# Edge counts of a graph layer by strips of 32 targets, with 320-wide one-hots and transposes

**Trace summary.** One profiled execution on the slowest core, in us unless ns is written; L12 is line 12 of the kernel. 1 busy time (PEld: TensorE's weight loads), 2 busy tenths in 40 slices (PEclk: granted clock), 3 DMA queues, 4 the chain that ended last, 5 costly groups with the idle time before them and its releaser, 6 DMA issues.

```text
span 782.3 us, 12607 instructions
## 1 busy us (share of the span) xinstructions
PE 609.0 (78%) x3974; PEld 331.4 (42%) x3975; DVE 563.1 (72%) x1285; ACT 230.1 (29%) x317; POOL 257.9 (33%) x199
## 2 busy tenths in 40 slices
PE   1578999999999999996587499696789593959700
PEld 0234544444445454443373266354455441525300
DVE  7989999999995689999965638383747473451377
ACT  6411111111114224333442324242333332311080
POOL 6622222111220027678545504233342424030212
PEclk9999999999999999999598799898989896988955
DMA  6870000000001623433652927666675849250579
GB/s 227 315 282 1 1 0 0 0 0 0 0 1 43 262 102 135 146 128 134 189 183 88 278 107 185 222 173 233 144 264 127 279 105 324 85 84 3 109 250 258
DMA packets 35175, 106.98 MB, mean 137 GB/s; under 512 B 8961, under 2 KB 9374, under 8 KB 35102
## 3 DMA queue, kind: packets, MB, share of 16 engines
q1 hardware_dynamic: 25054, 74.38, 25.8%
q0 software_dynamic: 8896, 27.38, 15.5%
q10 hardware_dynamic: 1152, 4.19, 1.9%
HBM read 72.27 MB, written 33.67 MB: 135 GB/s over the span
## 4 chain that ended last, share of the span: by engine, by line
PE 52%; DVE 23%; DMA 10%; issue 9%; POOL 2%; DVEq 1%; ACT 1%; POOLq 1%; SPq 0%; ACTq 0%
PE ps L1398 12%; PE ps L1603 5%; DMA counts<-x_rows,ids 5%; PE ps L1604 5%; PE ps L1605 5%; PE ps L1433 4%; PE ps L1434 4%; PE ps L1435 4%; PE ps L1583 3%; PE ps L1584 3%; PE ps L1585 3%; PE ps L1565 2%; DVE last_ends L1134 2%; DMA stage<-wst_in 2%; DVE wbuf L1047 2%
## 5 line engine op out<-in xcount | busy, mean ns | idle before, releaser
L969 DVE TENSOR_SCALAR wbuf<-early,src_f 128x1250 f16<-128x1250 f16 (+1 forms) x172 | 112.2, 653 | 7.6 <-issue 7.2
L1398 PE MATMUL ps<-wbuf 128*128 128x512 f16 x516 | 103.1, 355 | 15.9 <-DVE wbuf L970 15.8
L547 POOL DMA_INDIRECT acc_rows<-work,ids_out x24 | 47.6, 1982 | 205.9 <-DVE work L1263 205.9
L432 POOL TENSOR_TENSOR work<-work 128x1024 f16<-128x1024 f32 x19 | 40.4, 2128 | 216.6 <-ACT work L678 150.6
L1583 PE MATMUL ps<-counts,wbuf 128*128 128x296 f16 (+4 forms) x256 | 76.7, 305 | 40.0 <-issue 39.2
L1221 DVE SCALAR_TENSOR_TENSOR wbuf<-stage,wbuf 128x1024 f16<-128x1024 f32 x56 | 67.1, 1218 | 14.9 <-ACT wbuf L769 14.8
L1398 PEld LDWEIGHTS ps<-wbuf 128*128 128x128 f16 x516 | 47.2, 101 | 71.7 <-DVE wbuf L970 35.1
L1584 PE MATMUL ps<-counts,wbuf 128*128 128x296 f16 (+4 forms) x256 | 76.6, 305 | 0.6 <-issue 0.6
L1603 PE MATMUL ps<-wbuf,counts 128*128 128x512 f16 x192 | 76.9, 401 | 0.0
L1604 PE MATMUL ps<-wbuf,counts 128*128 128x512 f16 x192 | 76.7, 400 | 0.0
L1585 PE MATMUL ps<-counts,wbuf 128*128 128x296 f16 (+4 forms) x256 | 76.3, 303 | 0.0
(11 more groups left out here) (270 smaller groups left out, 1102.1 us busy)
## 6 DMA issues: line engine op xcount, KB each, us to landing
stage<-wst_in SPq DMA_DIRECT2D x72, 512.0 KB, 6.5
t<-x_in SPq DMA_DIRECT2D x2, 4096.0 KB, 14.9
acc_rows<-work SPq DMA_DIRECT2D x10, 512.0 KB, 3.4
x_rows<-work SPq DMA_DIRECT2D x10, 512.0 KB, 2.6
wbuf<-b_in ACTq DMA_DIRECT2D x8, 512.0 KB, 7.3
wbuf<-acc_rows SPq DMA_DIRECT2D x8, 512.0 KB, 7.5
out_dram<-t SPq DMA_DIRECT2D x4, 512.0 KB, 11.5
out_dram<-wbuf SPq DMA_DIRECT2D x4, 512.0 KB, 7.1
```

What stands on the lines that cost most here:

```text
L969: v.tensor_scalar(onehots[:, u * OHW:u * OHW + w], iota16[:, 0:w], src_f[:, ds(k, 1)], None, ALU.is_equal)
L1398: ins = mm(count_ps[:, lo:lo + w], onehots[:, u * OHW + NP:(u + 1) * OHW], onehots[:, u * OHW + lo:u * OHW + lo + w], start=start, stop=Fa ...
```

**Starting point.**

- median of three runs: 785.33 us (781.92 to 785.43)
- the profiled execution: 783.95 us, its span 782.3 us
- mean granted TensorE clock: 0.909 of full speed
- TensorE busy: 609.0 us (78%)
- VectorE busy: 563.1 us (72%)
- ScalarE busy: 230.1 us (29%)
- GpSimd busy: 257.9 us (33%)

**Reference program.**

```python
def reference(x, src, dst, L0_gnn_W, L0_gnn_b, ...):
    def _L0_gnn_ref(x, edge_index, W, b):
        ei = edges and one self loop for each node
        row, col = (ei[0], ei[1])
        h = jnp.einsum('nd,od->no', x, W) + b                       # 1250 x 1024
        deg = jnp.zeros((num_nodes,), dtype=h.dtype).at[row].add(1.0)
        deg_inv_sqrt = deg ** (-0.5)
        norm = deg_inv_sqrt[row] * deg_inv_sqrt[col]
        return jax.ops.segment_sum(norm[:, None] * h[col], row, num_segments=num_nodes)
    x = x + _L0_gnn_ref(_layernorm(x, axis=-1), jnp.stack([src, dst]), L0_gnn_W, L0_gnn_b)
    x = x + _L0_ffn_ref(_layernorm(x, axis=-1)[None], ...)          # top 2 of 8 experts
    return x
```

**Patch.** The counts are made by 40 strips (windows) of 32 targets. A pair of one-hots is now 128 wide (source modulo 128) and 320 wide (a key of source tile and target within the strip; the compare adds the strip's offset to an iota first). A strip takes five tiles of edges in straight code and a loop of two for what is left, in a ring of 16 buffers. Its product has sources modulo 128 on the partitions; ScalarE copies it out, and TensorE turns each block by ten float32 transposes into the old layout. The loop over the tiles is unrolled: two steps count two blocks each, six steps one block each, with the linear layer in quarters between the strips. GpSimd has no work left in stage 1: VectorE makes the low parts of weights and rows and writes the 8-bit remainders itself, layernorm statistics are taken in four groups, the linear layer is evicted by ScalarE, and its bias is added by a matmul. Four rows of `x` tiles instead of two are reloaded early. The core of the diff:

```diff
-RING = 9
-MAIN = 2 * RING - 1
+NW = 4 * NT
+WD = P // 4
+WK = NT * WD
+MAIN = 5
+RING = 16
 EXTRA = 2
 ETP = ET + MAIN + EXTRA
 NSTEP = -(-(ET - MAIN) // EXTRA)
-SPLIT = 1024
-OHW = NP + P
+SPLIT = 4096
+OHW = P + WK
+COUNT_GROUPS = (0, 1, 2, 3), (4, 5, 6, 7), (8, 9)
+NG = len(COUNT_GROUPS)
+STEP_BLOCKS = (0, 1), (2, 3), (4,), (5,), (6,), (7,), (8,), (9,)
+NORM_GROUPS = (0,), (1,), (2, 3, 4, 5), (6, 7, 8, 9)
+QUARTERS = 4
+AGAIN = 4
...
-        count_ps = ps[:, 0:NP]
+        count_ps = [bank(0), bank(1)]
+        raw_ps = [bank(2)[:, 0:WK], bank(7)[:, 0:WK]]
...
-            for q in range(PIECES):
-                split_lo(q, w_hi, w_lo)
-                if q == 1:
-                    xs_lo(0)
-            xs_lo(1)
-            count_lo_8_copy(0)
-            with pool.Fori(1, NT - 1) as m:
-                xs_lo(m + 1)
-                count_lo_8_copy(m)
-            count_lo_8_copy(NT - 1)
...
+            def raw_out(w):
+                m, j = w // 4, w % 4
+                act.wait_ge(raw_done, w + 1)
+                a.activation(raw_counts[m % 2].rearrange("p (h d) -> p h d", d=P)[:, :, j * WD:(j + 1) * WD],
+                             raw_ps[w % 2].rearrange("p (h d) -> p h d", d=WD), ACT.Copy).then_inc(raw_read, 1)
+
             def count_hi(m):
-                act.wait_ge(count_done, m + 1)
-                settle(act)
-                a.activation(ct_hi[:, ds(m * NP, NP)], count_ps, ACT.Copy).then_inc(count_hi_read, 1)
+                for g, his in enumerate(COUNT_GROUPS):
+                    q, at = NG * m + g, m * NP + his[0] * P
+                    act.wait_ge(count_done, q + 1)
+                    a.activation(ct_hi[:, at:at + len(his) * P], count_ps[q % 2][:, 0:len(his) * P], ACT.Copy
+                                 ).then_inc(count_hi_read, 1)
 
...
+            def h_out(m, lin_ps=lin_ps):
+                act.wait_ge(lin_done, m + 1)
+                a.activation(t[:, m * D:(m + 1) * D], lin_ps, ACT.Copy, scale=1.0 / WSCALE).then_inc(lin_read, 1)
...
+            def norm_stats(n):
+                for r in NORM_GROUPS[n]:
+                    for h in range(2):
+                        step.did(v.bn_stats(stats5[:, r, 6 * h:6 * h + 6], t[:, r * D + h * HALF:r * D + (h + 1) * HALF]))
+                step.wait()
+                for r in NORM_GROUPS[n]:
+                    step.did(v.bn_aggr(mv5[:, r, :], stats5[:, r, :]))
+                step.wait()
...
+            def xs_lo(m):
+                dve.wait_ge(xs_hi_done, m + 1)
+                v.tensor_tensor(xs[:, D:], xn, xs[:, 0:D], ALU.subtract).then_inc(xs_done, 1)
+
+            def weight_lo(q):
+                s, cs = q % STAGES, slice(q * D, (q + 1) * D)
+                dve.wait_ge(w_hi_done, q + 1)
+                v.scalar_tensor_tensor(w_lo[:, cs], stage[:, s * D:(s + 1) * D], WSCALE, w_hi[:, cs],
+                                       ALU.mult, ALU.subtract).then_inc(w_lo_done, 1)
...
+            step.did(v.tensor_scalar(key[:, 0:ET], dst_i[:], float(NT), None, ALU.mult))
+            step.did(v.tensor_scalar(src_i[:], src_i[:], P - 1, None, ALU.bitwise_and))
+            step.did(v.tensor_scalar(dst_i[:], dst_i[:], WD - 1, None, ALU.bitwise_and))
+            step.wait()
+            step.did(v.tensor_copy(src_lo[:, 0:ET], src_i[:]))
+            step.link(v.scalar_tensor_tensor(key[:, 0:ET], dst_i[:], -float(NT - 1), key[:, 0:ET], ALU.mult, ALU.add))
+            step.link(v.tensor_tensor(src_f, src_f, src_lo[:, 0:ET], ALU.subtract))
+            step.did(v.scalar_tensor_tensor(key[:, 0:ET], src_f, WD / P, key[:, 0:ET], ALU.mult, ALU.add))
...
-            def onehot_pair(m, k, u, n, w=N):
-
-                dve.wait_ge(onehot_used, n + 1)
-                v.tensor_scalar(onehots[:, u * OHW:u * OHW + w], iota16[:, 0:w], src_f[:, ds(k, 1)], None, ALU.is_equal)
-                v.tensor_scalar(onehots[:, u * OHW + NP:(u + 1) * OHW], iota16[:, ds(m * P, P)], dst_f[:, ds(k, 1)],
-                                None, ALU.is_equal).then_inc(onehot_done, 1)
-
-            def edge_onehots(m):
-                first = dve.value_load(ranges[0:1, 0, ds(m, 1)], min_val=0, max_val=ET - 1)
-                steps = dve.value_load(ranges[0:1, 1, ds(m, 1)], min_val=0, max_val=SPLIT ** 2 - 1)
+            def onehot_pair(w, k, slot):
+                at = slot * OHW
+                v.tensor_scalar(onehots[:, at:at + P], iota16[:, 0:P], src_lo[:, ds(k, 1)], None, ALU.is_equal)
+                return v.tensor_scalar(onehots[:, at + P:at + OHW], iota16, float(w * WK), key[:, ds(k, 1)],
+                                       ALU.add, ALU.is_equal)
+
+            def window_onehots(w):
+                first = dve.value_load(ranges[0:1, w:w + 1], min_val=0, max_val=ET - 1)
+                steps = dve.value_load(ranges[0:1, NW + w:NW + w + 1], min_val=0, max_val=SPLIT ** 2 - 1)
                 s0, s1 = steps // SPLIT, steps % SPLIT
                 for u in range(MAIN):
-                    onehot_pair(m, first + u, u % RING, m * MAIN + s0 * EXTRA + u, N if u else NP)
+                    n = w * MAIN + u
+                    if n >= RING:
+                        dve.wait_ge(onehot_used, n - RING + 1)
+                    onehot_pair(w, first + u, n % RING).then_inc(onehot_done, 1)
                 with dve.If(s1 > s0):
                     with dve.Fori(s0, s1) as i:
                         k = dve.snap(first + MAIN + (i - s0) * EXTRA).with_bounds(min_val=0, max_val=ETP - EXTRA)
                         for u in range(EXTRA):
 
-                            onehot_pair(m, k + u, RING + u, m * MAIN + i * EXTRA + (MAIN + u + RING - 1 - EXTRA))
+                            dve.wait_ge(extra_used, i * EXTRA + (u + 1))
+                            onehot_pair(w, k + u, RING + u).then_inc(extra_done, 1)
 
             def count_lo(m):
-                dve.wait_ge(count_hi_read, m + 1)
-                dve.wait_ge(count_lo_done, m)
-
-                v.tensor_tensor(ct_lo_16[:], count_ps, ct_hi[:, ds(m * NP, NP)], ALU.subtract).then_inc(count_lo_read, 1)
+                for g, his in enumerate(COUNT_GROUPS):
+                    q, cs = NG * m + g, slice(m * NP + his[0] * P, m * NP + (his[-1] + 1) * P)
+                    dve.wait_ge(count_hi_read, q + 1)
+                    v.tensor_tensor(ct_lo[:, cs], count_ps[q % 2][:, 0:len(his) * P], ct_hi[:, cs],
+                                    ALU.subtract, saturate=False).then_inc(count_lo_read, 1)
 
             def xt_lo(m):
+                at = m % 2 * 2 * D
                 dve.wait_ge(xt_hi_done, m + 1)
-                v.tensor_tensor(xt[:, ds((m % 2) * 2 * D + D, D)], xt_ps, xt[:, ds((m % 2) * 2 * D, D)],
-                                ALU.subtract).then_inc(xt_lo_done, 1)
-
-            def h_copy(m, lin_ps=lin_ps):
-                dve.wait_ge(lin_done, m + 1)
-                for n in range(2):
-                    ins = v.scalar_tensor_tensor(t[:, ds(m * D + n * HALF, HALF)], lin_ps[:, n * HALF:(n + 1) * HALF],
-                                                 1.0 / WSCALE, b_row[:, n * HALF:(n + 1) * HALF], ALU.mult, ALU.add)
-                ins.then_inc(lin_read, 1)
+                v.tensor_tensor(xt[:, at + D:at + 2 * D], xt_ps, xt[:, at:at + D], ALU.subtract).then_inc(xt_lo_done, 1)
 
             dve.wait_ge(consts_done, EDGE_CONSTS)
-            dve.sem_inc(onehot_used, RING - 1)
-            edge_onehots(0)
+            dve.sem_inc(extra_used, EXTRA)
+            for q in range(3):
+                weight_lo(q)
+            window_onehots(0)
+            xt_lo(0)
+            for q in range(3, 5):
+                weight_lo(q)
             dve.wait_ge(x1_in, 16)
-            layernorm_a(1)
-            xt_lo(0)
-            count_lo(0)
-            layernorm_b(1)
-            edge_onehots(1)
-            dve.wait_ge(b_in, 16)
-            dve.wait_ge(xrest_in, 16)
-            base = step.k
-            LINKS1 = 8
-            with dve.Fori(1, NT - 1) as m:
-                step.enter((m - 1) * LINKS1 + base)
-                layernorm_a(m + 1)
-                count_lo(m)
-                layernorm_b(m + 1)
-                xt_lo(m)
-                edge_onehots(m + 1)
-                h_copy(m - 1)
-                assert step.k == LINKS1
-            step.enter((NT - 2) * LINKS1 + base)
+            norm_stats(1)
+            norms = 2
+            for m, blocks in enumerate(STEP_BLOCKS):
+                windows = [4 * k + j for k in blocks for j in range(4)]
+                if m:
+                    window_onehots(windows[0])
+                else:
+                    norm_rstd(1)
+                if norms < len(NORM_GROUPS) and m + 1 == NORM_GROUPS[norms][0]:
+                    dve.wait_ge(xrest_in, 16)
+                    norm_stats(norms)
+                    window_onehots(windows[1])
+                    norm_rstd(norms)
+                    xn_of(m + 1)
+                    norms += 1
+                else:
+                    xn_of(m + 1)
```

(245 more changed lines are left out.)

165 lines of the change are left out of this document (93 added, 72 removed).

**Forecast.** Stage 1 was taken as bound by TensorE and VectorE, both full. First steps to 98 us, six of 17.5 to 203, 28 more to 231 instead of about 258, save about 27 us: 758 us, range 738 to 773.

**Outcome.** Slower: a run takes 1.5% more time than it did.

The changed kernel takes 793.91 us (791.82 to 797.23) against 784.25 us; the ratio is 1.0151, 95% interval 1.0108 to 1.0193: 1.5% slower, where 758 us was forecast. The profiled execution has a span of 791.8 us against 782.3.

What follows compares the result with a forecast made beforehand.

Steps and rivals of the forecast that it cites:

- The pair of one-hots falls from 0.62 to 0.37 us: Stage 1, VectorE: narrowing to a 320-wide compare of 0.21 us cuts a pair from 0.62 to 0.37 us.
- The rival forecast: Stage 1: two-operation compare loses the fast rate, pair 0.7 us, VectorE holds every step, about 790 us; chance of slower 0.09.
- A steady step takes about 17.5 us, held by TensorE: Stage 1, one block per step: about 17.5 us on TensorE and 16 on VectorE, where TensorE took 21.0.
- The first two steps end at 98 us, by 80 us of VectorE's work: Stage 1 start, four blocks: 16 strips at 2.3 us, weight remainders, all layernorm statistics and evictions fill VectorE from 18 to 98 us.
- Six steps of 17.5 us follow: Rest of stage 1's block steps: six steps of 17.5 us lead from 98 to 203 us.
- The degrees and two linear layers take 28 us: End of stage 1: degrees and the two last linear layers take 28 us, to 231, against about 258 in the old kernel.
- Nothing later changes: After stage 1: everything stays as it was, so the about 27 us saved there are the whole gain.

Runs made afterwards that it cites:

- the late bias: Against the changed kernel, TensorE adds both halves of tile 0's bias at the end of its linear layer; 776.87 us, ratio 0.9930 to the old kernel.

**Why the prediction was wrong.**

The main cause of the loss is one new wait. The linear layer of the first tile now adds its bias by a matmul, half of it in the middle of the layer; the row it needs comes by a 2 KB transfer that was issued behind fourteen others and landed at 55.7 us. TensorE, whose next work stands behind that matmul, waited 19.3 us for it, and VectorE, its ring full, 13.6 us. The prediction put this wait at nothing. With the same matmul asked for later, and nothing else changed, the kernel took 776.9 us instead of 793.9, 0.7% faster than the old one (784.3 and 782.1 us beside the two); with the transfer moved ahead in the list, and TensorE's order as it was, it took 783.5 us and the wait 8.8.

Point by point, the steps dated by ScalarE's copies of the linear layers out of PSUM:

- *The pair of one-hots falls from 0.62 to 0.37 us.* Right: 0.37 us. The rival forecast, that the two-operation compare loses the fast rate and brings 790 us, did not come true; the loss of the same size has another cause.
- *A steady step takes about 17.5 us, held by TensorE.* Right: 17.9 to 18.8 us in five of the six, and the plain step stayed 17.87 us when VectorE's strips were relieved of their loads and branches. VectorE, forecast at 16 us, was busy only 10.7 to 14.2 us in these five, beside its idle time at loads and branches.
- *The first two steps end at 98 us, by 80 us of VectorE's work.* This is the step that failed: they ended at 120.4 us. 16.1 us of the 22 is the wait for the bias; the prediction spoke of the bias matmul's columns and of the bias add that leaves VectorE, and never asked by which way and when the row arrives. With the wait taken away they end at 104.3 us. The 6 us left fit VectorE's work, by estimate: a strip was priced at 2.3 us and costs 3.0, since loads and branches take 1.1 us of it and not 0.5, which is 11 us for 16 strips; the statistics of four tiles, 4.8 us, that were priced here fell into a later step. With the late bias, the second of the two steps took 43.0 us, and 31.0 with the loads and branches left out; that variant also left out the strips' extra pairs, two of them in this step, about 1.2 us on VectorE.
- *Six steps of 17.5 us follow.* They took 118.6 us instead of 105, because one of them took 28.0 us. The prediction had put all statistics into the first two steps; VectorE's run for tiles 6 to 9 stands in the fourth of these six. With the late bias and the statistics of three tiles left out in this step and of three in the second, this step took 22.8 us and the kernel 771.1. Taking the statistics one tile at a time gave nothing (795.6 us): the steps became 18 to 24 us, so the work moved, and it grew by the short operations repeated for each tile.
- *The degrees and two linear layers take 28 us.* 31.6 us, from 239.0 to 270.6.
- *Nothing later changes.* Nearly: stage 1 ends 12.9 us later and the span is 9.5 us longer. The aggregation does not regain any of it: its last addition comes 13.3 us later (380.70 against 367.45 us). The 3.4 us are regained in the experts; why stays open, and the old kernel's own runs range from 781.9 to 785.4 us.

The terms add up: 16.1 us of wait, 6.3 in the first steps, 13.6 in the six and 3.6 behind them make the 39.6 us by which the last linear layer comes later than the forecast 231 us. Even without the wait, stage 1 gains only 3 us on the old kernel (254.5 against 257.8 us), since the two-block steps and the step with the statistics take back most of what the plain steps save, 3.1 us each.

The waits also cost clock. TensorE's granted clock was 1.00 throughout the old stage from 80 to 260 us; in the changed kernel it was 0.53 from 40 to 60 us, around the wait, and 0.66 to 0.74 in the stretches from 80 to 120 and from 180 to 200 us, where TensorE waited for strips. After such an idle time matmuls of 512 columns started 0.43 us apart, and 0.22 at full rate (TensorE, changed kernel), the two levels of 1.2 and 2.4 GHz:

```profile
90.44 0.63 PE L1540 MATMUL ps<-wbuf 128*128 128x512 f16 x1
90.87 0.63 PE L1541 MATMUL ps<-wbuf 128*128 128x512 f16 x1
...
98.38 0.38 PE L1540 MATMUL ps<-wbuf 128*128 128x512 f16 x1
98.59 0.38 PE L1541 MATMUL ps<-wbuf 128*128 128x512 f16 x1
```

The Trainium skill, "TensorE: Matmul & The Clock Gate", section "What's actually happening", says that the throttled state is the default and that activity releases it; these rows agree. In the step of 28.0 us TensorE was busy 21.8 us with 107 matmuls at a clock of 0.76; in a plain step 107 matmuls took 16.8 us at 1.00. How much of the step's length this makes up was not measured by itself.

**What to carry to other kernels.**

When a change moves a small term (a bias, a scale) to another engine, write down by which transfer its operand comes, what is issued before it, and which engine waits for it first: a 2 KB row cost 17 us because it stood last but one in a list and was asked for early. Price a finer split by what stands between the pieces, loads and branches included, from a row of the kernel. And look up in which step each one-off piece of work falls; spreading it over the steps won nothing here (795.6 against 793.9 us), since each step that took a share grew and short operations were repeated.

**What the hardware showed that was not expected.**

- A transfer of 2 KB took 7.3 us from issue to landing behind large stores, and 8.8 us when it was issued at 36.7 us behind 512 KB weight pieces and a 4 MB load. The Trainium skill, "DMA: Bandwidth & Descriptors", section "Queues, rings and completion order", says that each DMA engine takes a queue's descriptors in ring order; both times fit that, and no run here shows the order itself. Whether another engine's queue brings the row sooner was not tried.
- VectorE stood idle about 1.1 us before a strip's first compare. With the register loads and branches left out, the compares of successive strips followed each other without a gap, 1.87 us a strip in place of 2.98. The old kernel, with one such set of loads for a whole block, shows 0.3 us of idle, once in 21 us.
- In the old kernel the first compare of a block (1280 wide) took 2.19 us, the 1250-wide ones behind it 0.54; the first 128-wide one took 1.24 us, most others 0.25. Both fell together with GpSimd's two long operations, 2.13 us from 110.92 us and 1.51 us from 112.98. In the changed kernel GpSimd is idle from 20 to 280 us, and no 320-wide compare took over 0.31 us. That taking work off GpSimd relieved VectorE was not tested by a run of its own.
